# Compressed interaction network on one core: stacked half tiles, a second id buffer, a split first load and new orders

## The chip, the core and the metric

The kernel runs on one core of one Trainium2 chip. The metric is the device time of one execution in microseconds; the time of a kernel is the median over its runs. Engines are named as in the profile: PE (matrix products; PEld loads its weights), DVE (vector), ACT (scalar), POOL (GpSimd) and SP (issues transfers).

## What is computed

2048 samples have 39 ids each. Every id picks a row of 16 numbers from its table, which gives e with shape (2048, 39, 16). Three layers follow; x0 is e, and xk begins as e:

```python
z = einsum('bhd,bkd,hks->bsd', x0, xk, W) + b     # s = 128
z = relu(z)
# layers 0 and 1: xk of the next layer is z[:, :64], the other half goes to the output
# layer 2: all 128 go to the output
logit = sum(concat(outputs), axis=-1)              # sum over d
```

The 256 sums and 16 dense features pass through a small network (272 to 512 to 256 to 1). All in float32.

## The kernel before, in words

**Tiles.** 128 samples form a block (16 blocks). The 16 values of d are worked off in 4 steps of 4, so one step has 512 columns (4 values of d times 128 samples), and there are 64 steps. The contraction over pairs (h, k) is cut into tiles of 128 pairs: 7 for layer 0 (pairs folded by symmetry, 117 rows, one of them 78) and 20 each for layers 1 and 2. A tile is one product x0*xk made by DVE for 512 columns, then multiplied by its weights on PE and added up in PSUM (`acc`, one bank for each layer). In layers 1 and 2 the 20th tile has only 64 pairs: its lower 64 weight rows are zero.

**Pairs and kinds.** DVE makes two tiles in one instruction. A pair is of one of three kinds. F: PE multiplies in float32 (two matmul instructions for a tile). P and D: the product is split in a high and a low part, and PE takes three faster passes for a tile, high by low weights and high by high weights (part h), and low by high weights (part l). ACT makes the high parts; the low parts are made by POOL (kind P, product in SBUF) or by DVE (kind D, product `zD` in PSUM, one buffer).

**Orders written out by hand.** A step has four segments: "0" (layer 0 of the following step), "H" (the first seven pairs of layer 2), "1" (layer 1 of the following step), "T" (the last three pairs of layer 2). `VECTOR` gives DVE's order in each; a letter is a multiply, `l` the low part of the oldest D pair that still lacks one. `TENSOR` gives PE's order of parts: `1l2` is the low part of pair 2 of segment "1". `SCALAR_AT` and `POOL_AT` hang other work of ACT and POOL on a place (segment, how many high or low parts stand before it). `maps0` and `maps1` (function `maps`) read a finished layer 0 or 1 from PSUM and write xk of the next layer; DVE's segment "1" waits for `maps0`, its "H" for `maps1`. `RF` to `RDL` are numbers of buffers.

**Embeddings.** POOL gathers the 39 fields of the next block with one indirect transfer each (`gather`); `SLOTS` says how many follow each of the 36 low parts that POOL makes in a block. When all have landed, ACT lays them side by side (`embD`), PE transposes them in two halves, ACT copies these to SBUF (`half0`, `half1`, function `transposed`), SP writes them to a scratch in DRAM in five copies (`write_x0`), and from there SP loads the tiles: `rep` and `rot` (`load_rot`, layer 0), `bcA` and `bcB` (`load_bcA`, `load_bcB`, layers 1 and 2). In a block's third step SP's order is: three `bcB` loads, the ids of the next block but one, the first scratch write, then `rep` and `rot` of the next block. The ids have one buffer, `ids_sb`; SP reloads it when the gathers of a block have landed, and POOL waits for that load in the same step.

Of the kernel before, what the change touches and what calls it, by code (L numbers as in the profile page):

```python
# [5 lines left out]
F32 = mybir.dt.float32  # L6
# [5 lines left out]
P = 128  # L12
FIELDS = 39
# [23 lines left out]
    "0": "PFPF",  # L37
    "H": "DPlDPlDFFl",
    "1": "PDPFlFDPlDPFl",
# [11 lines left out]
SCALAR_AT = {  # L51
    "top2": ("H", 3),
    "top3": ("1", 4),
    "embD": ("1", 0),
    "top1": ("1", 5),
    "maps2": ("H", 2),
    "maps0": ("H", 5),
    "maps1": ("0", 1),
    "rep": ("T", 0),
    "half0": ("1", 2),  # L60
    "half1": ("1", 7),
    "dense": ("H", 2),
}
# [35 lines left out]
def tiles_of(seg, pos):  # L99

    return 1 if seg == "0" and pos == 3 else 2

# [6 lines left out]
def build(nc, ins, y_out):  # L109
# [3 lines left out]
    with ExitStack() as ctx:  # L113
# [27 lines left out]
        bias, bt1, bt2, wt3 = columns[:, 0:3], columns[:, 3:7], columns[:, 7:9], columns[:, 9:11]  # L141
        ids_sb = sb("ids_sb", [P, FIELDS], I32)
        emb = sb("emb", [P, FIELDS, D])
# [41 lines left out]
        s_ids = sem("s_ids_in")  # L185
        s_early = sem("s_first_fields_gathered")
# [6 lines left out]
        s_rot = sem("s_rot_in")  # L193
        s_rep_in = sem("s_rep_in")
# [143 lines left out]
        def _(sp):  # L338
            def load_ids(b):
                sp.dma_start(ids_sb[:, :], ins["ids"][bass.ds(b * P, P), :]).then_inc(s_ids, 16)  # L340
# [7 lines left out]
            def load_rot(b, k):  # L348
                col = b * BCOLS + k * CHUNK
                for j in range(SHIFTS):  # L350
                    sp.dma_start(rep[j * FIELDS:(j + 1) * FIELDS, :],
                                 x0_rows(j, col, [[PITCH, FIELDS], [1, CHUNK]])).then_inc(s_rep_in, 16)
                sp.dma_start(rot[:, :, :], x0_rows(1, col, [[PITCH, P], [SHIFTS * PITCH, TILES0], [1, CHUNK]])
                             ).then_inc(s_rot, 16)
# [9 lines left out]
            def load_bcB(b, k, q):  # L364
                sp.dma_start(bcB[:, GROUP * q:GROUP * (q + 1), :],
                             x0_rows(5 * (q + 2), b * BCOLS + k * CHUNK,
                                     [[PITCH, P], [11 * PITCH, GROUP], [1, CHUNK]])).then_inc(s_bcB[q], 16)
# [24 lines left out]

            sp.wait_ge(s_trout, 1)
            write_chunk(0, 0, 0)
            sp.wait_ge(s_early, 16 * EARLY_FIELDS)
            sp.wait_ge(s_gather, gathered(0))
            load_ids(1)
# [14 lines left out]
            def body(b):  # L412
                for k in range(STEPS):
# [11 lines left out]
                    if k == 0:  # L425

                        wait_count(sp, s_tr, 3 * b + 2)
                        load_dense(b)
                    if k == 2 and not last(b):
                        sp.wait_ge(s_gather, gathered(b + 1))  # L430
                        load_ids(b + 2)
# [26 lines left out]
        def _(pool):  # L458
            nc.gpsimd.memset(ident[:, :], 0.0).then_inc(s_id0, 1)
# [10 lines left out]
            def low(st, seg, i):  # L470
# [4 lines left out]
                wait_count(pool, s_usedP, st.count("P", n + 1 - RPL))  # L475
                nc.gpsimd.tensor_tensor(loP[:rows, n % RPL, :, :], zP[:rows, n % RPZ, :, :],  # L476
# [13 lines left out]
            pool.wait_ge(s_ids, 16)  # L490
            for f in range(FIELDS):
                gather(f, s_early if f < EARLY_FIELDS else s_gather)
            pool.wait_ge(s_ids, 32)
            pool.wait_ge(s_embD, 1)
            for f in range(AHEAD_FIELDS):
                gather(f)
# [4 lines left out]
            def body(b):  # L501
# [216 lines left out]
        def _(dve):  # L718
# [31 lines left out]
            def low(st, seg, i):  # L750
# [4 lines left out]
                rows = P if LAYER[seg] else ROWS0  # L755
                nc.vector.tensor_tensor(loD[:rows, n % RDL, :, :], zD[:rows, :, :],  # L756
# [244 lines left out]
```

## Time and profile before

| | |
|---|---|
| median of 3 runs | 2474.1 us (2473.74 to 2474.35) |
| profiled execution: its time | 2475.11 us |
| profiled execution: its span | 2473.3 us |
| PE busy | 2387.6 us, 97% |
| DVE busy | 2266.7 us, 92% |
| POOL busy | 2138.0 us, 86% |
| ACT busy | 1460.1 us, 59% |
| granted PE clock, mean | 0.996 |

The span is from the first to the last instruction of the profiled execution. Busy time counts the engine's instructions; transfers that POOL issues count as POOL's time, the pauses between them don't. Waits and the chain of work give for each idle stretch what ended it. A step of the kernel takes some 37 us, and its place can be found in a timeline by DVE's first product of layer 0, `zP<-rot`.

### The profile page before, as it was taken

The numbers are of one execution on the slowest core, as the hardware profiler recorded it, in microseconds if no ns is written. First come the engines' busy times: TensorE is split into PE (matmuls) and PEld (weight loads), VectorE is DVE, ScalarE is ACT, GpSimd is POOL, SyncE is SP. The second block draws the span as 40 slices with busy tenths as digits, with TensorE's granted clock in tenths as the row PEclk, the third lists the DMA queues.
The fourth block names the chain that finished last, engine by engine and source line by source line (L and its number), as shares of the span: only waits on it lengthen the run. The fifth ranks groups of instructions, "written<-read, shape, count | busy, mean of one in ns | idle before, by whom it ended". The sixth has DMA issues, their size and how long they took to land.

```text
span 2473.3 us, 32883 instructions
## 1 busy us (share of the span) xinstructions
PE 2387.6 (97%) x8972; PEld 1625.0 (66%) x8972; DVE 2266.7 (92%) x2004; ACT 1460.1 (59%) x1738; POOL 2138.0 (86%) x1379
## 2 busy tenths in 40 slices
PE   0899999999999999999999999999999999999999
PEld 0566666666666666666666666666666666666666
DVE  1799999999999989999998999999999999999996
ACT  1456565565656556565665656656565665656664
POOL 6789898889898888999888988898899889988864
PEclk9999999999999999999999999999999999999999
DMA  3856665675756756765665756756765666856751
GB/s 89 290 181 220 228 221 192 192 230 182 260 193 202 230 173 212 239 206 186 211 226 180 251 182 201 240 178 223 236 197 191 211 224 190 264 172 200 241 177 38
DMA packets 277470, 504.67 MB, mean 204 GB/s; under 512 B 24736, under 2 KB 35504, under 8 KB 277184
## 3 DMA queue, kind: packets, MB, share of 16 engines
q1 hardware_dynamic: 256960, 499.02, 61.5%
q0 software_dynamic: 20480, 5.28, 1.9%
q8 instruction: 14, 0.23, 0.0%
q14 instruction: 16, 0.13, 0.0%
HBM read 478.66 MB, written 25.57 MB: 204 GB/s over the span
## 4 chain that ended last, share of the span: by engine, by line
PE 89%; POOL 6%; issue 3%; DMA 1%; DVE 1%; ACT 0%; POOLq 0%; SPq 0%; ACTq 0%
PE acc L829 85%; POOL emb L466 3%; POOL loP L476 3%; PE misc L869 1%; PE misc L877 1%; PE misc L870 1%; PE misc L838 1%; PE misc L884 0%; DMA rot<-x_scratch 0%; DVE zP L744 0%; DMA x_scratch<-x0T 0%; ACT hiD L590 0%; DVE zD L748 0%; DVE loD L756 0%; DMA emb<-in_tbl,ids_sb 0%
## 5 line engine op out<-in xcount | busy, mean ns | idle before, releaser
L476 POOL TENSOR_TENSOR loP<-zP,hiP 128x1024 fp32r<-128x1024 f32 (+1 forms) x576 | 1375.5, 2399 | 132.6 <-PE acc L829 95.3
L829 PE MATMUL acc<-zF,wF 128*128 128x512 f32 (+2 forms) x1920 | 902.6, 595 | 0.0
L585 ACT ACTIVATE hiP<-zP 128x1024 fp32r<-128x1024 f32 (+1 forms) x576 | 609.5, 1058 | 347.7 <-DVE zP L744 236.0
L590 ACT ACTIVATE hiD<-zD 128x1024 fp32r<-128x1024 f32 x448 | 460.0, 1027 | 535.0 <-DVE zD L748 319.2
L466 POOL DMA_INDIRECT emb<-in_tbl,ids_sb x640 | 608.8, 951 | 177.5 <-issue 148.7
L756 DVE TENSOR_TENSOR loD<-zD,hiD 128x1024 fp32r<-128x1024 f32 x448 | 547.8, 1223 | 74.7 <-ACT hiD L590 68.9
L829 PEld LDWEIGHTS acc<-zF,wF 128*128 128x128 f32 (+2 forms) x1920 | 361.6, 190 | 285.3 <-issue 247.8
L829 PE MATMUL acc<-hiP,wL 128*128 128x512 f32 (+1 forms) x1152 | 529.7, 460 | 3.5 <-ACT hiP L585 3.5
L829 PE MATMUL acc<-hiP,wH 128*128 128x512 f32 (+1 forms) x1152 | 453.9, 394 | 0.0
L829 PE MATMUL acc<-loP,wH 128*128 128x512 f32 (+1 forms) x1152 | 407.3, 435 | 13.0 <-POOL loP L476 12.7
L829 PE MATMUL acc<-hiD,wL 128*128 128x512 f32 x896 | 405.0, 452 | 4.4 <-ACT hiD L590 4.4
L829 PE MATMUL acc<-hiD,wH 128*128 128x512 f32 x896 | 352.2, 393 | 0.0
L829 PEld LDWEIGHTS acc<-loP,wH 128*128 128x128 f32 (+1 forms) x1152 | 213.4, 188 | 118.0 <-issue 55.6
L829 PE MATMUL acc<-loD,wH 128*128 128x512 f32 x896 | 282.9, 397 | 0.0
L829 PEld LDWEIGHTS acc<-hiP,wL 128*128 128x128 f32 (+1 forms) x1152 | 217.0, 188 | 90.1 <-issue 42.9
L829 PEld LDWEIGHTS acc<-hiP,wH 128*128 128x128 f32 (+1 forms) x1152 | 217.6, 189 | 87.5 <-issue 45.7
L748 DVE TENSOR_TENSOR zD<-bcB,xk 128x1024 f32<-128x1024 f32 x192 | 235.2, 1225 | 8.4 <-ACT xk L604 4.0
L829 PEld LDWEIGHTS acc<-hiD,wL 128*128 128x128 f32 x896 | 169.4, 189 | 69.7 <-issue 31.0
L829 PEld LDWEIGHTS acc<-hiD,wH 128*128 128x128 f32 x896 | 169.6, 189 | 62.4 <-issue 30.2
L744 DVE TENSOR_TENSOR zP<-rot,rep_or_xk 117x1024 f32<-117x1024 f32 x128 | 155.2, 1213 | 49.5 <-DMA rot<-x_scratch 48.2
L829 PEld LDWEIGHTS acc<-loD,wH 128*128 128x128 f32 x896 | 165.3, 189 | 37.3 <-issue 3.4
L744 DVE TENSOR_TENSOR zP<-bcA,rep_or_xk 128x1024 f32<-128x1024 f32 x128 | 155.5, 1215 | 25.5 <-ACT rep_or_xk L604 25.2
(73 smaller groups left out, 2141.7 us busy)
## 6 DMA issues: line engine op xcount, KB each, us to landing
bcB<-x_scratch SPq DMA_DIRECT2D x192, 1024.0 KB, 5.4
bcA<-x_scratch SPq DMA_DIRECT2D x128, 1024.0 KB
rot<-x_scratch SPq DMA_DIRECT2D x64, 1792.0 KB
x_scratch<-x0T SPq DMA_DIRECT2D x64, 390.0 KB
rep<-x_scratch SPq DMA_DIRECT2D x192, 78.0 KB
emb<-in_tbl,ids_sb POOLq DMA_INDIRECT x640, 2.4
bcA<-in_w_rows SPq DMA_DIRECT2D x2, 1280.0 KB, 9.0
wt<-in_W_top SPq DMA_DIRECT2D x2, 512.0 KB, 11.1
```

The costliest lines, as they stand in the source:

```text
L466: pool.indirect_dma_start(emb[:, field, :], None, ins[f"tbl_{field}"][:, :], bass.IndirectOffsetOnAxis(ap=ids_sb[:, field:field + 1], axis ...
L476: nc.gpsimd.tensor_tensor(loP[:rows, n % RPL, :, :], zP[:rows, n % RPZ, :, :], hiP[:rows, n % RPH, :, :].bitcast(F32), ALU.subtract).then_ ...
L585: nc.scalar.activation(hiP[:rows, n % RPH, :, :], zP[:rows, n % RPZ, :, :], ACT.Copy).then_inc(s_hiP, 1)
L590: nc.scalar.activation(hiD[:rows, n % RDH, :, :], zD[:rows, :, :], ACT.Copy).then_inc(s_hiD, 1)
L744: nc.vector.tensor_tensor(zP[:rows, n % RPZ, 0:tiles, :], x0, xk, ALU.mult).then_inc(s_mulP, 1)
L748: nc.vector.tensor_tensor(zD[:rows, 0:tiles, :], x0, xk, ALU.mult).then_inc(s_mulD, 1)
L756: nc.vector.tensor_tensor(loD[:rows, n % RDL, :, :], zD[:rows, :, :], hiD[:rows, n % RDH, :, :].bitcast(F32), ALU.subtract).then_inc(s_loD, 1)
L829: mm = nc.tensor.matmul(acc[:, layer, :], w, x, start=begin and t == 0, stop=end and t == len(terms) - 1)
L838: t = nc.tensor.transpose(misc[:2 * FIELDS, j * P:(j + 1) * P], embD[:, d:d + 2, :].rearrange("p e f -> p (e f)"), ident[:, :])
L869: nc.tensor.matmul(misc[:, cols], wt1[:, t, cols], zsum[:, t, :], start=(t == 0), stop=False)
L870: mm = nc.tensor.matmul(misc[:, cols], wt1d[:, cols], denseT[:, :], start=False, stop=True)
L877: mm = nc.tensor.matmul(misc[:, m * P:(m + 1) * P], wt2[:, t, m * P:(m + 1) * P], h1[:, t, :], start=(t == 0), stop=(t == 3))
```

## The change

- The half tile of layers 1 and 2, before in a pair of kind F, lies now in a pair of kind D. Its 64 product rows are made twice (rows 0 to 63 and 64 to 127, from a load that repeats 64 rows). ACT makes the high part of all 128 rows; DVE then puts the low part over rows 64 to 127, and PE needs two passes over "high above low" in place of three. DVE's `low` of such a pair is two instructions of 512 columns, one of them on 64 rows. The numbers of pairs of each kind and of F tiles (15 in a step) stay.
- The ids are loaded into `ids_in` a block earlier, and POOL copies them to `ids_sb` when the gathers have landed.
- The first load of `rot` is two transfers, of 3 and 4 tiles.
- All orders and places are new; `RF` is 4 and `RPL` 3; 13 fields are gathered ahead for block 1 instead of 10.
- The descriptor memory of POOL's transfers (`dynamic_dma_scratch_size`) is 8192 bytes of a partition; where nothing is given it is 16384.
- The third `bcB` load is two transfers, 3 tiles and the repeated half tile.

```diff
 VECTOR = {
-    "0": "PFPF",
-    "H": "DPlDPlDFFl",
-    "1": "PDPFlFDPlDPFl",
+    "0": "PPFF",
+    "H": "DPlDFPlDFl",
+    "1": "PDPFlFDPFlPDl",
     "T": "PDFl",
 }
 TENSOR = (
-    "0h0 top1 top2 0h1 0h3 dense 0l0 Hh0 Hh1 Hh2 Hl0 0h2 0l2 Hl2 Hh3 Hh4 Hh5 Hl1 top3 half0 Hl4 Hh6 "
-    "1h1 1h3 1h0 Hl3 1h4 1h2 1l0 1l1 1h6 1h5 half1 1l5 1l2 1h9 1h7 1l6 1l7 1h8 1l8 Th2 Th0 Tl0 Th1 "
-    "Tl1"
+    "0h0 0h2 top1 0h1 0h3 0l0 top2 Hh0 Hl0 dense Hh1 0l1 Hh3 Hh2 top3 Hh4 Hl2 Hl1 Hh6 half0 1h0 Hh5 "
+    "Hl5 Hl4 1h2 1h3 1l0 1h1 1l1 1h4 1h5 1l5 1h7 1l2 half1 1h8 1h9 1h6 1l6 1l9 Th0 1l8 Th2 Th1 Tl1 "
+    "Tl0"
 ).split()
 SCALAR_AT = {
-    "maps2": ("H", 2),
-    "maps0": ("H", 5),
-    "half0": ("1", 2),
-    "half1": ("1", 7),
+    "half0": ("1", 3),
+    "maps0": ("1", 0),
+    "half1": ("T", 2),
+    "maps2": ("H", 1),
...
 POOL_AT = {
-    "finish2": ("H", 1),
-    "add01": ("H", 0),
-    "add2": ("H", 1),
+    "finish2": ("1", 2),
+    "add01": ("0", 2),
+    "add2": ("1", 4),
 }
-RF, RPZ, RPH, RPL, RDH, RDL = 2, 3, 3, 2, 2, 2
+RF, RPZ, RPH, RPL, RDH, RDL = 4, 3, 3, 3, 2, 2
+FIRST_TILES = 3
-AHEAD_FIELDS = 10
+AHEAD_FIELDS = 13
 SLOTS = [
-    2, 1, 0, 2, 1, 0, 0, 0, 3,
-    2, 0, 1, 2, 4, 1, 0, 0, 2,
-    2, 0, 0, 0, 4, 0, 0, 2, 0,
-    1, 2, 1, 1, 0, 2, 0, 0, 3,
+    1, 3, 0, 2, 1, 0, 0, 0, 5,
+    2, 0, 0, 0, 6, 1, 0, 0, 1,
+    2, 0, 0, 0, 6, 0, 0, 1, 0,
+    0, 3, 0, 0, 0, 2, 0, 0, 3,
 ]
+def stacked(seg, pos):
+    return LAYER[seg] > 0 and slot_of(seg, pos) == TILES // 2 - 1
...
             def load_bcB(b, k, q):
+                row, col = 5 * (q + 2), b * BCOLS + k * CHUNK
+                tiles = GROUP if q < GROUPS_B - 1 else GROUP - 1
+                sp.dma_start(bcB[:, GROUP * q:GROUP * q + tiles, :],
+                             x0_rows(row, col, [[PITCH, P], [11 * PITCH, tiles], [1, CHUNK]])).then_inc(s_bcB[q], 16)
+                if tiles < GROUP:
+                    sp.dma_start(bcB[:, GROUP * q + tiles, :],
+                                 x0_rows(row + 11 * tiles, col, [[0, 2], [PITCH, HALF], [1, CHUNK]])
+                                 ).then_inc(s_bcB[q], 16)
...
+            def copy_ids(b):
+                pool.wait_ge(s_ids, 16 * b + 16)
+                nc.gpsimd.tensor_tensor(ids_sb[:, :], ids_in[:, :], zeros[:, :], ALU.add).then_inc(s_ids_copied, 1)
+                pool.wait_ge(s_ids_copied, b + 1)
...
                     if slot == EARLY_FROM and not last(b):
-                        pool.wait_ge(s_ids, 16 * b + 48)
+                        pool.wait_ge(s_gather, gathered(b + 1))
+                        copy_ids(b + 2)
                         pool.wait_ge(s_embD, b + 2)
...
+                if stacked(seg, PAIRS[seg].index(("D", i))):
+                    nc.vector.tensor_tensor(loD[:, n % RDL, 0, :], zD[:, 0, :],
+                                            hiD[:, n % RDH, 0, :].bitcast(F32), ALU.subtract)
+                    nc.vector.tensor_tensor(hiD[HALF:, n % RDH, 1, :], zD[HALF:, 1, :],
+                                            hiD[HALF:, n % RDH, 1, :].bitcast(F32), ALU.subtract).then_inc(s_loD, 1)
+                    return
...
+                halves = kind != "F" and stacked(seg, pos)
                 terms = [(x[:rows, weight(seg, pos, j)[1], :], z[:, j, :])
-                         for j in range(tiles_of(seg, pos)) for x in weights]
+                         for j in range(1 if halves else tiles_of(seg, pos)) for x in weights]
+                if halves and part == "l":
+                    both = (hiP if kind == "P" else hiD)[:, n % (RPH if kind == "P" else RDH), 1, :]
+                    terms += [(x[:, weight(seg, pos, 1)[1], :], both) for x in (wL, wH)]
...
-    nc = bacc.Bacc("TRN2", target_bir_lowering=False, num_devices=1)
+    nc = bacc.Bacc("TRN2", target_bir_lowering=False, num_devices=1, dynamic_dma_scratch_size=8192)
```

## Rows read from the trace of the kernel before

**Rows 1.** The page: busy time by engine; the chain that ended last.
```profile
PE 2387.6 (97%) x8972; PEld 1625.0 (66%) x8972; DVE 2266.7 (92%) x2004; ACT 1460.1 (59%) x1738; POOL 2138.0 (86%) x1379
PE 89%; POOL 6%; issue 3%; DMA 1%; DVE 1%; ACT 0%; POOLq 0%; SPq 0%; ACTq 0%
```

**Rows 2.** Busy time, one block: stretch, length, PE PEld DVE ACT POOL, clock, DMA.
```profile
1025.16:1172.85 147.69, 147.69 (x559) 100.77 (x558) 141.19 (x126) 90.64 (x107) 132.75 (x86) 1.00 0.66 211
```

**Rows 3.** Timeline of PE: start, duration (us), instruction.
```profile
1004.70 0.39 PE L829 MATMUL acc<-hiD,wL 128*128 128x512 f32 x1
1004.92 0.39 PE L829 MATMUL acc<-hiD,wH 128*128 128x512 f32 x1
```

**Rows 4.** Timeline of DVE: first product of a step and last op before the next.
```profile
1099.47 1.22 DVE L744 TENSOR_TENSOR zP<-rot,rep_or_xk 117x1024 f32<-117x1024 f32 x1
...
2401.30 1.21 DVE L744 TENSOR_TENSOR zP<-rot,rep_or_xk 117x1024 f32<-117x1024 f32 x1
...
2435.56 1.22 DVE L756 TENSOR_TENSOR loD<-zD,hiD 128x1024 fp32r<-128x1024 f32 x1
```

**Rows 5.** Timeline of DVE and ACT: half tile; a D pair, its high and low parts.
```profile
1028.55 0.68 DVE L741 TENSOR_TENSOR zF<-rot,rep_or_xk 78x512 f32<-78x512 f32 x1
1029.14 1.22 DVE L748 TENSOR_TENSOR zD<-bcB,xk 128x1024 f32<-128x1024 f32 x1
...
1032.81 1.23 DVE L748 TENSOR_TENSOR zD<-bcB,xk 128x1024 f32<-128x1024 f32 x1
1033.95 1.21 DVE L744 TENSOR_TENSOR zP<-bcB,xk 128x1024 f32<-128x1024 f32 x1
1034.08 1.02 ACT L590 ACTIVATE hiD<-zD 128x1024 fp32r<-128x1024 f32 x1 [0.92 <-DVE zD L748]
1035.13 1.23 DVE L756 TENSOR_TENSOR loD<-zD,hiD 128x1024 fp32r<-128x1024 f32 x1
```

**Rows 6.** Waits of DVE: total us, times, longest.
```profile
DVE loD L756 <- ACT hiD L590: 68.9, 63, 3.3
```

**Rows 7.** Timeline of ACT in a block's third step (begins 1063.84).
```profile
1077.80 1.33 ACT L604 ACTIVATE rep_or_xk<-acc,columns 64x512 f32<-64x512 f32 x2 [0.29 <-PE acc L829]
1079.86 1.36 ACT L626 ACTIVATE embD<-emb 128x624 f32<-128x624 f32 x1
1083.06 0.58 ACT L633 ACTIVATE x0T<-misc 78x512 f32<-78x512 f32 x1
```

**Rows 8.** Timeline of SP's queue in the same step: scratch write, loads of layer 0.
```profile
1083.81 0.92 SPq L371 DMA_DIRECT2D x_scratch<-x0T  x2
1089.96 1.38 SPq L351 DMA_DIRECT2D rep<-x_scratch  x3
1091.44 0.42 SPq L353 DMA_DIRECT2D rot<-x_scratch  x1
```

**Rows 9.** Timeline of POOL: gathers after a long pause; groups, 451.1 to 882.2.
```profile
451.17 0.96 POOL L466 DMA_INDIRECT emb<-in_tbl,ids_sb  x1 [3.29 <-issue]
882.28 0.94 POOL L466 DMA_INDIRECT emb<-in_tbl,ids_sb  x1 [5.70 <-issue]
2173.63 0.94 POOL L466 DMA_INDIRECT emb<-in_tbl,ids_sb  x1 [3.17 <-PE acc L829]
...
L466 POOL DMA_INDIRECT emb<-in_tbl,ids_sb x113 | 107.4, 951 | 28.9 <-issue 25.9 <-PE acc L829 0.6
```

**Rows 10.** Waits of PE: total us, times, longest.
```profile
PE acc L829 <- POOL loP L476: 12.7, 10, 3.4
```

**Rows 11.** Timeline at the start: first product, first matmul, end of layer 0.
```profile
69.05 1.22 DVE L744 TENSOR_TENSOR zP<-rot,rep_or_xk 117x1024 f32<-117x1024 f32 x1 [47.23 <-DMA rot<-x_scratch]
71.48 0.79 PE L829 MATMUL acc<-hiP,wL 117*128 117x512 f32 x1 [3.55 <-ACT hiP L585]
79.88 2.39 PE L850 MATMUL misc<-ident 128*128 128x128 f32 x20
```

**Rows 12.** Groups of POOL by form: a small addition.
```profile
L542 POOL TENSOR_TENSOR zsum<-sum 128x128 f32<-128x128 f32 x16 | 7.4, 460 | 1.3
```

More of the change, by code:

```diff
@@ L185, in build @@
         s_ids = sem("s_ids_in")
+        s_ids_copied = sem("s_ids_copied")
+        s_zeros = sem("s_zeros_ready")
         s_early = sem("s_first_fields_gathered")
@@ L193, in build @@
         s_rot = sem("s_rot_in")
+        s_rot_first = sem("s_first_rot_tiles_in")
         s_rep_in = sem("s_rep_in")
@@ L339, in load_ids @@
             def load_ids(b):
-                sp.dma_start(ids_sb[:, :], ins["ids"][bass.ds(b * P, P), :]).then_inc(s_ids, 16)
+                sp.dma_start(ids_in[:, :], ins["ids"][bass.ds(b * P, P), :]).then_inc(s_ids, 16)
             def load_dense(b):
@@ L352, in load_rot @@
                                  x0_rows(j, col, [[PITCH, FIELDS], [1, CHUNK]])).then_inc(s_rep_in, 16)
-                sp.dma_start(rot[:, :, :], x0_rows(1, col, [[PITCH, P], [SHIFTS * PITCH, TILES0], [1, CHUNK]])
-                             ).then_inc(s_rot, 16)
+                tiles = TILES0
+                if first(b) and k == 0:
+                    tiles = TILES0 - FIRST_TILES
+                    sp.dma_start(rot[:, :FIRST_TILES, :], x0_rows(1, col, [[PITCH, P], [SHIFTS * PITCH, FIRST_TILES],
+                                                                          [1, CHUNK]])).then_inc(s_rot_first, 16)
+                sp.dma_start(rot[:, TILES0 - tiles:, :], x0_rows(1 + SHIFTS * (TILES0 - tiles), col, [
+                    [PITCH, P], [SHIFTS * PITCH, tiles], [1, CHUNK]])).then_inc(s_rot, 16)
             def load_bcA(b, k):
@@ L425, in body @@
                     if k == 0:
+                        if not last(b):
+                            sp.wait_ge(s_ids_copied, b + 2)
+                            load_ids(b + 2)
                         wait_count(sp, s_tr, 3 * b + 2)
@@ L458, in _ @@
         def _(pool):
+            nc.gpsimd.memset(zeros[:, :], 0).then_inc(s_zeros, 1)
+            pool.wait_ge(s_zeros, 1)
             nc.gpsimd.memset(ident[:, :], 0.0).then_inc(s_id0, 1)
@@ L475, in low @@
                 wait_count(pool, s_usedP, st.count("P", n + 1 - RPL))
+                if stacked(seg, PAIRS[seg].index(("P", i))):
+                    nc.gpsimd.tensor_tensor(loP[:, n % RPL, 0, :], zP[:, n % RPZ, 0, :],
+                                            hiP[:, n % RPH, 0, :].bitcast(F32), ALU.subtract)
+                    nc.gpsimd.tensor_tensor(hiP[HALF:, n % RPH, 1, :], zP[HALF:, n % RPZ, 1, :],
+                                            hiP[HALF:, n % RPH, 1, :].bitcast(F32), ALU.subtract).then_inc(s_loP, 1)
+                    return
                 nc.gpsimd.tensor_tensor(loP[:rows, n % RPL, :, :], zP[:rows, n % RPZ, :, :],
@@ L763, in run_segment @@
                 if seg == "0":
-                    dve.wait_ge(s_rot, 16 * c + 16)
+                    if st.steps() < 0:
+                        dve.wait_ge(s_rot_first, 16)
+                    else:
+                        dve.wait_ge(s_rot, 16 * c + 16)
                     dve.wait_ge(s_rep, c + 1)
@@ L776, in run_segment @@
                         continue
+                    if seg == "0" and pos == 1 and st.steps() < 0:
+                        dve.wait_ge(s_rot, 16)
                     if seg == "1" and pos >= DOUBLE and pos % 2 == 0:
-                        dve.wait_ge(s_bcB[(pos - DOUBLE) // 2], 16 * c + 16)
+                        q = (pos - DOUBLE) // 2
+                        dve.wait_ge(s_bcB[q], (16 if q < GROUPS_B - 1 else 32) * (c + 1))
                     multiply(st, seg, pos)
@@ L964, in crossed_weights @@
         tiles = w[(p[:, None] + offset[None, :]) % FIELDS, (p % HALF)[:, None]]
-        tiles[HALF:, TILES - 1] = 0.0
+        tiles[HALF:, TILES - 1] = tiles[:HALF, TILES - 1]
         out[f"w{layer}_rows"] = tiles
```

31 lines of the change are left out of this document (16 added, 15 removed).

## The prediction

> **What bounds the kernel now.** The page comes first: PE is busy for 97% of the span, DVE for 92%, POOL for 86%, and the chain that ended last lies for 89% on PE [rows 1]. Shares over the span hide how close the others are, so the second view is one undisturbed block (four steps): 147.69 us, PE busy in all of it, DVE in 141.2 [rows 2]. PE is the bound by rows, but not by much. DVE's real need is longer than its busy time, because it also waits for the high parts that ACT makes. The step near the end in which nobody holds it up takes from 2401.30 to 2435.56 plus the 1.14 to the next op, 35.40 us [rows 4], 141.6 in a block. So a block has 6.1 us of slack on DVE, 1.5 in a step. DVE's waits for ACT (68.9 us, 63 times [rows 6]) are mostly in steps where PE holds ACT's buffers.
>
> POOL is the third. Its 132.8 us in a block [rows 2] leave out the idle time before its gathers, 28.9 us for 113 of them [rows 9], 10 for a block's 39; it has about 5 us to spare. Where it hasn't, PE shows it: 12.7 us of waiting for low parts, in ten places [rows 10].
>
> **The change, part by part.**
>
> *Passes.* The kinds are as many as before, so PE's saving is one pass for the half tile of each of layers 1 and 2: two in a step, 128 in all. Passes start 0.22 to 0.23 us apart [rows 3]; the block would shrink by 8 x 0.228 = 1.8 us, to 145.9, and the run by 29 us, if PE stayed the bound.
>
> *DVE's order.* Here I see the cost. In the old order every D has a product behind it before its `l`. In the new one segment "1" ends with "D l". The rows of a D pair give the price: ACT starts the high part 1.27 us after the product's start, takes 1.02, and the low part starts at 2.32 [rows 5]. One op in between covers 1.14 of it; with none, DVE stands still for 1.18 us in every step. It is the stacked pair, so its low part is also two ops of 0.60 each (a 512-column op is followed 0.59 us later [rows 5]) instead of one of 1.14: 0.06 for each of two pairs, 0.12. The last D of "H" is now followed by F and l alone. After the last high part of "H", `maps0` needs its 1.33 us [rows 7] before "1" may start: from the D's start 2.30 + 0.08 + 1.33 = 3.71, where DVE comes after 1.14 + 1.18 + 1.20 = 3.52; 0.2 more. Against that one "D P l" (0.05 to 0.15 of waiting) and one "l D" (1.26 apart instead of 1.14) fall away, -0.2. Sum: 35.40 + 1.18 + 0.12 + 0.2 - 0.2 = 36.70 in a step, 146.8 in a block. That is over PE's 145.9. So DVE becomes the bound, and of the 1.8 us in a block 0.9 stay. From the start to the tail there are 15.5 blocks: -14 us. What would cover the 1.18 is gone by the order itself; if PE holds DVE up on top (in the step with `top1`), a block loses again up to 0.7. Bounds: -29 and 0.
>
> *The late load of layer 0.* In the third step of a block the chain embD, transpose, x0T, scratch write, `rot`, first product was already tight: x0T was copied at 1083.06, the write issued at 1083.81, `rot` at 1091.44, and the product that needs it started at 1099.47 [rows 4, 7, 8], 35.63 after the step's begin, where a free step takes 35.4 to 35.5. The new order puts `half0` behind three high parts of "1" instead of two, and behind `dense`. From the step's begin: last D of "H" at 12.3, its high part done at 14.6, `maps0` with its output half 2.1, embD 1.2, dense 0.2, three high parts 3.1: 21.1 against 19.2. 1.9 later, while the product is due 1.2 later (36.7 for 35.5): with a margin of about 0.2 DVE waits 0.5 us in a block, 15 times, +7.5 us. Bounds 0 (DVE late anyway) and 1.7 a block.
>
> *Gathers.* POOL stops at some gathers for no semaphore of the program: before those at 451.17, 882.28 and 2173.63 it pauses 3.29, 5.70 and 3.17 us, and between two of them lie exactly 113 gathers [rows 9]; two more lie between. Gathers 146, 259, 372, 485 and 598 of the 640 are hit. A fixed count that no loop of the kernel has looks like a ring that is full and must drain. The change halves the memory for it (16384 to 8192 bytes), so I expect the pause every 56 gathers, ten times instead of five. The Trainium skill's page SBUF — State Buffer (section SBUF size: 192, 224, or 256?) puts the ring of these transfers into that memory, and DMA: Bandwidth & Descriptors (The descriptor swizzle) counts nine descriptors for each engine in a transfer to 128 partitions; 16384 bytes hold 1024 of 16 bytes, and 1024/9 is 113, which the trace agrees with; by that rule half the memory gives 56. What a pause costs depends on its place. With the same phase (33 + 56n) the new `SLOTS`, which bundles gathers into 15 runs for 20, put three of the ten inside a run, where earlier gathers are still in flight, one behind a single low part, and six behind a long break with nothing to drain. Three at 4 us and one at 2.5 are 15 us of POOL; with RPL at 3 I charge 10. The five of before cost some 3 each, 15 (rows 10 has most of it). So -5. Bounds: -15 (all covered) and +25 (ten at the mean of the three rows, 4.05, in full).
>
> *Ids.* POOL's wait for the ids goes, a copy comes (under 0.46 us, the time of a larger addition [rows 12]); POOL has the slack, 0. At the start the copy lies on the path: +0.4.
>
> *Start.* Three tiles of `rot` land before seven, so the first product starts before 69.05, at best by 3.5 us. But the next product waits for the other four tiles, and PE's second part (`0h2`) needs the third product. PE ended layer 0 at 79.88 [rows 11]; I take 1.4 us off, with the copy 1. Bounds -3 and +0.7. With 13 fields ahead POOL is less late in the first block, where PE waited about 4 us for it: -2 (0 to -4).
>
> **Sum.** -14 + 7.5 - 5 - 1 - 2 = -14.5 on the profiled execution's 2475.1 us (span 2473.3 and 1.8 around it): 2460.6. The median of the runs is 1.0 lower: 2459.6; I say 2460.
>
> **Rivals.**
>
> *A: PE stays the bound.* Then all 29 us come, with the same 5, 1 and 2 at gathers and start: 2475.1 - 37 - 1 = 2437. For it: PE was busy in all of the block. Against: the 36.70, which no buffer shortens, as a wait in DVE's own order. It would need the high part to come 0.5 us earlier.
>
> *B: slower, by the drains.* Ten pauses of which most fall into runs, because the phase isn't as I assume, at a time when POOL has half the slack in front of a faster PE. At 4.05 each in full they cost 40 instead of 10: 2460 + 30 = 2490; at the old rate of 3 each, 2480. It decides from 2.5 us a pause on. I name 2484. For it: a burst of six gathers (0.95 each and the idle time before them, [rows 9]) puts POOL some 7 us behind already. Against: RPL 3, and the place of the pauses.
>
> *C: no change, by the late load.* If the scratch write comes late by more than I think, DVE waits 1.7 us a block instead of 0.5: +18, 2478; at 1.3 it is 2472. I name 2474. The Trainium skill's DMA: Bandwidth & Descriptors (Why a DMA increments its semaphore by 16 and not by 1) says that a copy is spread over as many engines as divide its slowest dimension; that of the repeated half tile is 2, so two engines would carry it, and the write behind it would wait for them. No row here shows such a copy; by that rule C is the case.
>
> **How the numbers follow.** My forecast 0.42, with its own range 2452 to 2468; A 0.13; B 0.22; C 0.23. A measurement of this kernel tells about 0.2%, 5 us, from no change: faster means under 2469, slower over 2479. Faster: nearly all of mine, A and a quarter of C, 0.57, less 0.05 for costs that I haven't seen: 0.52. Slower: B and a fifth of C, 0.27. The range goes from near A to B's middle, 2440 to 2486.
>
> **What would show it.** In the profile after, in DVE's timeline: an idle of about 1.2 us before the last `loD` of segment "1", in each step; steps near 36.7; PE busy about 99% in a block, waiting for high parts. If PE is busy in all of a block of 145.9, my main step is wrong and A right. Pauses of 3 us or more on POOL should be 56 gathers apart, or the ring is not what I think; if they cost PE over 20 us, B. First products of a block's last step that wait for `rot` show the late load; over 1 us each, C.

## The result, and the profile after

The changed kernel takes 2486.7 us (median of 5 runs, 2485.15 to 2488.46); the kernel before took 2474.1 us in the same series (2472.62 to 2474.84). The ratio is 1.0053, with a 95% interval of 1.0041 to 1.0065: slower by 12.6 us, where 2460 was predicted. The profiled execution took 2485.15 us, its span is 2483.3.

The page of the kernel after, busy time by engine and the chain that ended last [rows 1]:

```profile
PE 2375.8 (96%) x8844; PEld 1592.8 (64%) x8844; DVE 2285.7 (92%) x2132; ACT 1457.4 (59%) x1738; POOL 2135.4 (86%) x1396
PE 33%; DVE 23%; issue 17%; ACT 9%; POOL 8%; DMA 8%; SPq 1%; DVEq 1%; ACTq 0%; POOLq 0%
```

PE has 128 matmuls fewer (8844 for 8972), as planned. But the chain lies on PE for 33% only, where it was 89%. "Issue" and DVE have taken its place. So the bound has moved. One block shows it [rows 2]; stretch, length, busy time of PE, PEld, DVE, ACT, POOL, clock, DMA:

```profile
934.41:1083.32 148.91, 147.48 (x551) 98.78 (x550) 142.36 (x134) 90.47 (x108) 132.60 (x86) 1.00 0.67 210
```

The block is 1.22 us longer than the one before, and PE is no longer busy in all of it (99%). What DVE waited for in the whole execution (us in total, times, longest) [rows 6]:

```profile
DVE loD L794 <- ACT hiD L627: 72.2, 66, 2.1
DVE zP L781 <- DMA rot<-x_scratch: 50.1, 5, 44.8
DVE zP L781 <- ACT rep_or_xk L641: 11.8, 17, 5.6
DVE zP L781 <- DMA bcB<-x_scratch: 7.5, 13, 0.9
```

Before, the 68.9 us of waiting for high parts stood before several low parts, 38 us of them in the same one of the four steps of a block. Now nearly all of the 72.2 are one wait in one place, 1.09 us in each step. DVE's timeline over the end of segment "1" (start, duration, instruction, idle time before it and its cause) [rows 4, 5], and below it two begins of a step early in the run:

```profile
1019.35 1.22 DVE L785 TENSOR_TENSOR zD<-bcB,rep_or_xk 128x1024 f32<-128x1024 f32 x1
1021.67 0.69 DVE L794 TENSOR_TENSOR loD<-zD,hiD 128x512 fp32r<-128x512 f32 x1 [1.09 <-ACT hiD L627]
1022.37 0.69 DVE L796 TENSOR_TENSOR hiD<-zD,hiD 64x512 fp32r<-64x512 f32 x1
1023.10 1.22 DVE L781 TENSOR_TENSOR zP<-bcA,xk 128x1024 f32<-128x1024 f32 x1
```
```profile
133.92 1.21 DVE L781 TENSOR_TENSOR zP<-rot,rep_or_xk 117x1024 f32<-117x1024 f32 x1
...
170.76 1.21 DVE L781 TENSOR_TENSOR zP<-rot,rep_or_xk 117x1024 f32<-117x1024 f32 x1
```

From the D product to its low part 2.32 us pass, as in [rows 5], now with nothing between. The two short instructions start 0.70 apart, and the next product 0.73 after the second. The step from 133.92 to 170.76 takes 36.84 us, and six others of the run take no more than 0.04 longer: that is a step in which DVE waits for nothing outside its own order. The four steps from 953.08 on take 37.48, 37.14, 37.25 and 36.99. The step of 37.14, which the expectations below take for DVE's own, has 0.28 of other waits in it: 0.16 for a high part after "D P", 0.12 for `maps0`.

The place where DVE waits for `maps0` is the end of "H". First DVE from the last D product of "H" to the first product of "1", then ACT in the same stretch:

```profile
1003.03 1.23 DVE L785 TENSOR_TENSOR zD<-bcB,xk 128x1024 f32<-128x1024 f32 x1
...
1006.90 1.22 DVE L781 TENSOR_TENSOR zP<-bcA,rep_or_xk 128x1024 f32<-128x1024 f32 x1
```
```profile
1004.29 1.03 ACT L627 ACTIVATE hiD<-zD 128x1024 fp32r<-128x1024 f32 x1 [1.34 <-DVE zD L785]
1005.35 1.32 ACT L641 ACTIVATE rep_or_xk<-acc,columns 64x512 f32<-64x512 f32 x2
```

`maps0` (the second line of ACT) starts 0.03 after the high part ends, and DVE goes on 0.23 after `maps0` ends: 3.87 in all. Where DVE isn't held by it, this stretch takes 3.75.

The load of the repeated half tile: two stretches of one step, the first within the wide `bcB` loads, the second after the other engines have finished (columns as in the block above, the last two are DMA share and GB/s):

```profile
1149.00:1150.00 1.00, 1.00 (x6) 0.84 (x5) 1.00 (x2) 0.89 (x1) 0.84 (x2) 1.00 1.04 406
1166.00:1169.00 3.00, 3.00 (x11) 1.83 (x10) 3.00 (x4) 0.67 (x2) 2.84 (x5) 1.00 0.13 51
```

0.13 of 16 engines is two, which move 51 GB/s where the wide load moves 406. Whether what they still move is the half tile or the loads issued behind it, the trace doesn't say.

### The profile page after: what moved, and what is told of

It reads as the page before. It is cut to its first block, busy times and chain, and to the rows that moved or that the text cites. A ratio compares the mean times of both kernels' runs of the same rounds, so it can differ in the third digit from the quotient of the medians.

```text
span 2483.3 us, 33032 instructions
## 1 busy us (share of the span) xinstructions
PE 2375.8 (96%) x8844; PEld 1592.8 (64%) x8844; DVE 2285.7 (92%) x2132; ACT 1457.4 (59%) x1738; POOL 2135.4 (86%) x1396
## 4 chain that ended last, share of the span: by engine, by line
PE 33%; DVE 23%; issue 17%; ACT 9%; POOL 8%; DMA 8%; SPq 1%; DVEq 1%; ACTq 0%; POOLq 0%
PE acc L884 29%; DVE zD L785 6%; DVE zP L781 6%; DVE loD L799 5%; POOL emb L488 4%; DVE zF L778 4%; DMA bcB<-x_scratch 3%; POOL loP L504 3%; ACT hiD L627 3%; ACT hiP L622 3%; DMA x_scratch<-x0T 2%; DMA rot<-x_scratch 2%; DVE hiD L796 2%; PE misc L924 1%; ACT xk L641 1%
## 5 line engine op out<-in xcount | busy, mean ns | idle before, releaser
L504 POOL TENSOR_TENSOR loP<-zP,hiP 128x1024 fp32r<-128x1024 f32 (+1 forms) x576 | 1370.5, 2397 | 150.7 <-ACT hiP L622 146.8
L884 PE MATMUL acc<-hiP,wL 128*128 128x512 f32 (+1 forms) x1152 | 495.4, 430 | 18.6 <-ACT hiP L622 17.8
L884 PE MATMUL acc<-loP,wH 128*128 128x512 f32 (+1 forms) x1152 | 435.7, 459 | 22.8 <-POOL loP L504 21.1
L884 PE MATMUL acc<-hiD,wL 128*128 128x512 f32 x896 | 430.9, 481 | 0.0
L799 DVE TENSOR_TENSOR loD<-zD,hiD 128x1024 fp32r<-128x1024 f32 x320 | 390.1, 1219 | 7.4 <-ACT hiD L627 4.5
L884 PE MATMUL acc<-loD,wH 128*128 128x512 f32 x768 | 249.3, 392 | 0.0
L781 DVE TENSOR_TENSOR zP<-rot,rep_or_xk 117x1024 f32<-117x1024 f32 x128 | 150.2, 1213 | 50.6 <-DMA rot<-x_scratch 50.1
L884 PEld LDWEIGHTS acc<-loD,wH 128*128 128x128 f32 x768 | 144.3, 188 | 32.5
```

The costliest lines, as they stand in the source:

```text
L781: nc.vector.tensor_tensor(zP[:rows, n % RPZ, 0:tiles, :], x0, xk, ALU.mult).then_inc(s_mulP, 1)
L884: mm = nc.tensor.matmul(acc[:, layer, :], w, x, start=begin and t == 0, stop=end and t == len(terms) - 1)
```

## The experiments

Theory 1 is what the rows above suggest: DVE's own step became longer than PE's need, because a low part was put right behind its product, and because the two short instructions of a stacked low part cost more than I took. The rivals: PE's passes count after all; the bursts of gathers or the smaller ring; a transfer that comes late.

**Is it the place of the low part?** The last low part of segment "1" moves behind the next segment's first product, nothing else.

```diff
-    "1": "PDPFlFDPFlPDl",
-    "T": "PDFl",
+    "1": "PDPFlFDPFlPD",
+    "T": "PlDFl",
...
```

> The changed kernel with one edit: the low part of the last D pair of segment "1" is made behind the first product of "T" (DVE: ... P D | P l D F l), so that a product lies between it and its D. Theory 1 (DVE's own order is the bound: steps of 37.14 us, of which 1.1 are the idle time before that low part): the idle time goes, DVE needs about 36.05 in a step, and PE with 145.9 a block is the bound again; blocks of about 146.2 instead of 148.9, 15.5 of them, so about 2487 - 42 = 2445 us. Theory 2 (the pauses of POOL's gathers and the waits for POOL set the time): DVE's idle time only moves, 2487 within 5.

Measured 2467.7 us, ratio to before 0.9977 (0.9968 to 0.9986); 19 less than the kernel after. The place is a cause, but 23 us of the expected 42 are missing. The waits of DVE say where they went:

```profile
DVE zP L781 <- POOL loP L504: 48.8, 31, 4.7
...
DVE loD L794 <- ACT hiD L627: 11.5, 17, 2.1
```

The wait for high parts is down from 72.2 to 11.5, and that for POOL's low parts has grown from 5.8 us to 48.8. POOL's and DVE's timelines in one such step (four of six gathers left out):

```profile
1040.50 2.38 POOL L504 TENSOR_TENSOR loP<-zP,hiP 128x1024 fp32r<-128x1024 f32 x1 [0.39 <-ACT hiP L622]
1043.04 0.96 POOL L488 DMA_INDIRECT emb<-in_tbl,ids_sb  x1 [0.16 <-issue]
...
1049.30 0.94 POOL L488 DMA_INDIRECT emb<-in_tbl,ids_sb  x1 [0.30 <-issue]
1050.27 2.39 POOL L504 TENSOR_TENSOR loP<-zP,hiP 128x1024 fp32r<-128x1024 f32 x1
...
1052.69 1.22 DVE L781 TENSOR_TENSOR zP<-bcA,xk 128x1024 f32<-128x1024 f32 x1 [0.92 <-POOL loP L504]
```

Six gathers hold the low part back from 1043 to 1050; the product that needs the third `zP` buffer waits for it.

**Does stacking itself pay?** `stacked` gives False everywhere, the lower weight rows are zero again: three passes, one low instruction of 1024 columns; all the new orders stay.

> The changed kernel with the stacking alone undone: the half tile's D pair has one low part of 1024 columns on DVE and six passes on PE; orders, loads, buffers and ids as changed. Theory 1 (DVE is the bound, and the two short ops of a stacked low part cost 1.42 where one took 1.14): DVE falls by 0.56 to 36.6 a step, 146.3 a block; PE rises by 1.8 to 147.7 and is the bound: about 2470 us, faster than with the stacking. Rival (PE's passes still count): 128 passes of 0.228 come back, 2487 + 29 = 2516.

Measured 2479.13 us, 1.0022 (1.0013 to 1.0031); 7.5 less than after. Eight passes a block more, and yet faster: in the kernel after, the passes that stacking saves are worth less than DVE's longer low parts cost. The gain is smaller than expected because it ends at PE, which is the bound again. The chain that ended last, and a block:

```profile
PE 84%; POOL 8%; issue 4%; DVE 2%; ACT 1%; DMA 1%; SPq 0%; POOLq 0%; DVEq 0%; ACTq 0%
954.12:1102.38 148.26, 148.06 (x558) 100.67 (x558) 140.71 (x124) 90.38 (x107) 132.80 (x87) 1.00 0.67 211
```

The block is 0.6 us longer than the 147.7 that were expected of PE; over 15.5 blocks that is the 9 us between 2479 and 2470.

**The load of the repeated half tile.** In two transfers of 64 rows for one that repeats them.

```diff
-                    sp.dma_start(bcB[:, GROUP * q + tiles, :],
-                                 x0_rows(row + 11 * tiles, col, [[0, 2], [PITCH, HALF], [1, CHUNK]])
+                    for h in range(2):
+                        sp.dma_start(bcB[h * HALF:(h + 1) * HALF, GROUP * q + tiles, :],
+                                     x0_rows(row + 11 * tiles, col, [[PITCH, HALF], [1, CHUNK]])
...
```

> The changed kernel with the repeated half tile loaded by two transfers of 64 rows each instead of one with a repeated outer dimension of 2. If that one transfer runs on few engines and is late (DVE waits for bcB 13 times, 7.5 us in all): the waits go, about 2479 us. If its place in the queue, not its spread, makes it late: no change, 2487 within 3.

Measured 2477.26 us, 1.0012 (1.0003 to 1.0021), 9.4 less than after; DVE's waits for `bcB` are gone. The stretch in which two engines ran alone in the kernel after is empty here; this is what comes after the last loads, which end at about 1163.

```profile
1163.00:1166.00 3.00, 3.00 (x12) 1.78 (x11) 3.00 (x3) 1.06 (x1) 2.92 (x3) 1.00 0.02 7
```

**The ring alone, in the kernel before.** `dynamic_dma_scratch_size=8192` added to the kernel before.

> The kernel before with the descriptor memory of POOL's transfers at 8192 bytes instead of 16384, nothing else. Ring theory: pauses at gathers 33 + 56n instead of 33 + 113n; four of the ten fall inside a run of gathers (201, 369, 481, 537) and three behind a single low part (89, 425, 593), where it was three and two of five before: about 4 us more, 2478. Rival (the smaller ring is the reason that the changed kernel is slower): the whole 12 us, 2486. If the memory has nothing to do with the pauses: they stay 113 apart, 2474.

Measured 2480.08 us, 1.0025 (1.0015 to 1.0034), 6.5 more. The long pauses stand before gathers 89, 201, 369, 481, 537 and 593, all of them of the form 33 + 56n; before the other four places of that form there is none. The longest:

```profile
656.46 0.94 POOL L466 DMA_INDIRECT emb<-in_tbl,ids_sb  x1 [7.22 <-issue]
```

That is more than the 4 us of the ring theory and half of the rival's 12: in the kernel before, the smaller ring doesn't make up the whole difference.

**The price of the two short instructions.** DVE makes the low part of a stacked pair in one instruction, as for any other pair.

```diff
-                if stacked(seg, PAIRS[seg].index(("D", i))):
-                    nc.vector.tensor_tensor(loD[:, n % RDL, 0, :], zD[:, 0, :],
...
-                    return
```

> The kernel after, but DVE makes the low part of a stacked pair in one instruction of 1024 columns, as it does for every other D pair. Left out by this: the low part of the 64 stacked rows (PE adds the high part of these rows twice). Theory 1 (the mis-sized term: the pair of 512-column instructions occupies DVE for 0.70 + 0.72 us, not 2 x 0.60; one of 1024 takes 1.14; two stacked pairs in a step): DVE's step falls by 2 x 0.29 = 0.58 us, from some 37.2 to 36.6, that is 36 us over 62 steps if nothing else holds; PE's own need (36.5) and the waits for the repeated half tile take some back: 2450 to 2462. Theory 2 (the two instructions lie in DVE's idle time and the orders are what counts): within 8 us of the kernel after, 2479 or more.

Measured 2470.83 us, 0.9991 (0.9982 to 1.0000): 16 less than after, where 25 to 37 were expected and the rival allowed 8. The second step of a block, 37.14 in the kernel after, takes 36.84, so 0.30 is won in a step and not 0.58. Segment "1" gives all of its share: from its last D product to the next segment it is 3.46 us for 3.74. Layer 2 gives nothing. Its timeline at the end of "H":

```profile
1036.69 1.23 DVE L785 TENSOR_TENSOR zD<-bcB,xk 128x1024 f32<-128x1024 f32 x1
...
1040.85 1.22 DVE L781 TENSOR_TENSOR zP<-bcA,rep_or_xk 128x1024 f32<-128x1024 f32 x1 [0.57 <-ACT rep_or_xk L641]
```

The time saved there turns into a wait for `maps0`: from the D product to the first product of "1" the median is 3.88 us with one instruction and 3.87 with two, in the kernel after.

**Why are they so slow?** Two forms of the pair in one kernel.

```diff
...
+                    if seg == "1":
+                        nc.vector.tensor_tensor(loD[:, n % RDL, 0, :], zD[:, 0, :], ...)
+                        nc.vector.tensor_tensor(loD[:, n % RDL, 1, :], zD[:, 1, :], ...).then_inc(s_loD, 1)
+                    else:
+                        nc.vector.tensor_tensor(hiD[HALF:, n % RDH, 1, :], zD[HALF:, 1, :], ...)
+                        nc.vector.tensor_tensor(loD[:, n % RDL, 0, :], zD[:, 0, :], ...).then_inc(s_loD, 1)
```

> One look at the spacing of DVE's instructions, not at the time. In segment 1 the second instruction of the stacked low part works on all 128 rows and writes the spare half of loD, in place of rows 64 to 127 of hiD (the low part of these rows is left out there); in layer 2 the two instructions of the pair change places. Theory a (an instruction that begins at row 64 doesn't overlap with its neighbours): in segment 1 the second instruction starts 0.60 to 0.62 us after the first and the next one as long after it, 1.2 in all; in layer 2 it stays 1.42. Theory b (short subtractions of two SBUF tiles don't overlap at all): 1.4 in both. Theory c (the write in place, onto the tile that is read, costs): segment 1 falls to 1.2, and in layer 2 the pair is longer on the side of the in-place instruction.

DVE's timeline, first the pair of layer 2, then that of segment "1":

```profile
1002.91 0.69 DVE L800 TENSOR_TENSOR hiD<-zD,hiD 64x512 fp32r<-64x512 f32 x1
1003.62 0.69 DVE L802 TENSOR_TENSOR loD<-zD,hiD 128x512 fp32r<-128x512 f32 x1
...
1019.17 0.69 DVE L795 TENSOR_TENSOR loD<-zD,hiD 128x512 fp32r<-128x512 f32 x1 [1.09 <-ACT hiD L627]
1019.78 0.68 DVE L797 TENSOR_TENSOR loD<-zD,hiD 128x512 fp32r<-128x512 f32 x1
1020.38 1.21 DVE L781 TENSOR_TENSOR zP<-bcA,xk 128x1024 f32<-128x1024 f32 x1
```

On 128 rows the pair takes 0.61 + 0.60 = 1.21; an instruction starts some 0.08 us before the one ahead of it ends. The one on rows 64 to 127 is followed only after 0.71, for a duration of 0.69. Theory b falls: short subtractions do overlap. Theories a and c can't be told apart by these rows, since the instruction at row 64 is also the one that writes onto the tile it reads. The time of this kernel was 2475.71 us, a single run.

**Rows or place?** The other two combinations in one kernel: in segment "1" rows 64 to 127 into another tile, in layer 2 all rows in place.

> One look at DVE's spacing in the kernel after. In segment 1 the second short instruction of the stacked low part keeps rows 64 to 127 but writes the spare half of loD, not the tile that it reads (the low part of these rows is left out there); in layer 2 it writes in place but over all 128 rows (the high part of rows 0 to 63 is left out there). If the rows cost the overlap: segment 1 stays at 0.70 + 0.72, layer 2 falls to 0.60 between the two. If the write in place costs it: segment 1 falls to 0.61 + 0.60, layer 2 stays at 0.70. If only both together do, both fall.

DVE's timeline, the pair of layer 2, then that of segment "1":

```profile
1006.59 0.69 DVE L794 TENSOR_TENSOR loD<-zD,hiD 128x512 fp32r<-128x512 f32 x1
1007.20 0.68 DVE L800 TENSOR_TENSOR hiD<-zD,hiD 128x512 fp32r<-128x512 f32 x1
...
1022.90 0.69 DVE L794 TENSOR_TENSOR loD<-zD,hiD 128x512 fp32r<-128x512 f32 x1 [1.09 <-ACT hiD L627]
1023.61 0.69 DVE L797 TENSOR_TENSOR loD<-zD,hiD 64x512 fp32r<-64x512 f32 x1
1024.33 1.22 DVE L781 TENSOR_TENSOR zP<-bcA,xk 128x1024 f32<-128x1024 f32 x1
```

In place on all rows 0.61, on rows 64 to 127 into another tile 0.71 and 0.72: the rows do it. The time, 2487.45 us in a single run, is that of the kernel after, as it should be with segment "1" unchanged in length. Every instruction beside the one at row 64 begins at row 0; whether row 64 itself counts, or only that it isn't its neighbours' first row, no run here tells.

**The remedy for this one term.** Low part over rows 0 to 63, high part in rows 64 to 127; nothing else, in the kernel after.

```diff
-                    nc.vector.tensor_tensor(hiD[HALF:, n % RDH, 1, :], zD[HALF:, 1, :],
-                                            hiD[HALF:, n % RDH, 1, :].bitcast(F32), ALU.subtract).then_inc(s_loD, 1)
+                    nc.vector.tensor_tensor(hiD[:HALF, n % RDH, 1, :], zD[:HALF, 1, :],
+                                            hiD[:HALF, n % RDH, 1, :].bitcast(F32), ALU.subtract).then_inc(s_loD, 1)
```

> The kernel after, but the low part of a stacked half tile is written over rows 0 to 63 in place, the high part stays in rows 64 to 127 (the same sum on PE, since both halves have the same weights). If the rows cost the overlap: the pair takes 1.21 us for 1.42, the end of segment 1 goes from 3.74 to 3.52, the step falls by 0.22, 14 us in all: 2471 to 2477. If the write in place costs it: within 3 us of the kernel after, 2484 or more.

Measured 2473.87 us, 1.0001 (0.9992 to 1.0010): 12.8 us less than the kernel after, and no slower than before. It isn't the number of rows, then: 64 rows from row 0 on keep the overlap. The pair of segment "1":

```profile
1022.08 0.69 DVE L794 TENSOR_TENSOR loD<-zD,hiD 128x512 fp32r<-128x512 f32 x1 [1.09 <-ACT hiD L627]
1022.68 0.67 DVE L796 TENSOR_TENSOR hiD<-zD,hiD 64x512 fp32r<-64x512 f32 x1
1023.28 1.20 DVE L781 TENSOR_TENSOR zP<-bcA,xk 128x1024 f32<-128x1024 f32 x1
```

**Do the two repairs add up?** Low part moved and half tile in two transfers.

> Both repairs of the kernel after at once: the low part of the last D of segment 1 behind the first product of T, and the repeated half tile in two transfers of 64 rows. Theory 1 (two separate losses, the one 19 us, the other 9 us, both in DVE's step): they add up, 2457 to 2461. Theory 2 (POOL's low parts are the bound once DVE is freed; that was 49 us of DVE's waits in the run with the first repair alone): the second repair brings under 3 us more, 2465 to 2468.

Measured 2466.62 us, 0.9964 (0.9950 to 0.9977). Theory 2: POOL's low parts hold DVE for 47.4 us, and the second repair brings no more than 1 to 3 us; the intervals with and without it overlap.

**Even places for the gathers**, on top of both repairs.

```diff
 SLOTS = [
-    1, 3, 0, 2, 1, 0, 0, 0, 5,
-    2, 0, 0, 0, 6, 1, 0, 0, 1,
-    2, 0, 0, 0, 6, 0, 0, 1, 0,
-    0, 3, 0, 0, 0, 2, 0, 0, 3,
+    1, 2, 1, 1, 1, 1, 1, 1, 2,
+    1, 1, 1, 1, 2, 1, 1, 1, 2,
+    2, 0, 0, 0, 2, 1, 1, 1, 1,
+    1, 2, 1, 1, 1, 1, 1, 0, 1,
 ]
```

> The kernel with both repairs, and the gathers spread evenly: none to two behind each low part in place of bursts of up to six. Theory 1 (DVE's waits for POOL's low parts come from bursts that POOL can't make up for with three buffers): these waits fall from 49 us to under 10, DVE gets to its own 36.1 us a step, PE with 36.5 is the bound: 2438 to 2448. Theory 2 (POOL is at its limit in the mean, the place of the gathers doesn't matter): as the kernel with both repairs, within 4 us. Of the pauses 56 gathers apart fewer should be dear, since few gathers are in flight at any time.

Measured 2444.54 us, 0.9879 (0.9863 to 0.9895): 22 us for the same number of gathers. Theory 1. A block of it, and DVE's largest wait:

```profile
923.50:1069.87 146.37, 146.10 (x551) 99.22 (x549) 142.34 (x133) 90.55 (x108) 133.66 (x86) 1.00 0.67 213
```
```profile
DVE zP L782 <- DMA rot<-x_scratch: 68.2, 17, 45.2
```

PE is busy again in all but 0.27 us of the block. But the chain that ended last lies on PE for 51% and on DVE for 16%, where in the kernel before it was 89 and 1: the two are about level. The waits for POOL are no longer among DVE's largest, and the late load of layer 0 has come up behind them: 23.0 us in 16 places besides the first product's, 1.4 in a block.

**Which kernel needs the even places?** The same `SLOTS` alone, in the kernel before and in the kernel after.

> The kernel before with the even places for the gathers alone (as in the run of 2444.5 us). Theory 1 (PE is the bound there, its block of 147.69 us has no wait in it, and only the 12.7 us that PE waited for low parts can go): 2462 to 2470. Theory 2 (the gain of the even gathers doesn't need the changed kernel): some 22 us as there, 2450 to 2455.

> The kernel after with the even places for the gathers alone; the stall at the end of segment 1, the pair of 512-column instructions and the load of the repeated half tile stay. Theory 1 (DVE's own step of 37.14 us is the bound, in its own order): blocks stay at 148.5 to 148.9, only the cheaper pauses come back, 2476 to 2483. Theory 2 (the bursts of gathers are what made the kernel slower): 2465 or less.

Measured 2461.52 us, 0.9957 (0.9944 to 0.9971), and 2478.57 us, 1.0033 (1.0021 to 1.0045). Theory 1 in both, the first half a microsecond below its range. A block of the kernel after still takes this long with even gathers, with PE idle for 1.9 us of it:

```profile
1082.04:1230.68 148.64, 146.74 (x551) 99.08 (x550) 142.37 (x134) 90.73 (x108) 133.77 (x86) 1.00 0.67 210
```

So the bursts aren't what made the kernel slower. With even places in both, the changed kernel is 17 us slower than the old one, more than the 12.6 with the places that each had. The bursts are what kept the first repair from paying.

**What is stacking worth where PE is the bound?** The kernel of 2444.5 us without stacking.

> The kernel of 2444.5 us with the stacking undone: three passes for the half tiles, one low instruction of 1024 columns. Theory 1 (PE is the bound there, so the two passes a step count in full: 128 x 0.228 = 29 us, and DVE's shorter low part gives nothing back): 2470 to 2475. Theory 2 (DVE still sets the step, as in the kernel after, where undoing the stacking gave 7.5 us): 2436 to 2446.

Measured 2456.86 us, 0.9944 (0.9930 to 0.9957). Without stacking PE is the bound there (91% of the chain), so theory 1 has the sign, but the ratios differ by 0.65% only, 16 us of 29. A block:

```profile
923.21:1070.80 147.59, 147.59 (x558) 100.80 (x557) 140.86 (x125) 90.36 (x108) 133.73 (x86) 1.00 0.67 212
```

With 8 passes less, 147.59 would be 145.77; the stacked one takes 146.37. So 0.6 of the 1.8 us are lost once PE's need has fallen to the level of DVE's. That it is DVE's longer low parts and the late load that take them back is argued, not shown.

**The ring in the best kernel.** 16384 bytes again, `RF` 2 for 4 to make room.

> The kernel of 2444.5 us with 16384 bytes for the descriptors of POOL's transfers in place of 8192; to make room for it RF is 2 in place of 4. Theory 1 (the pause comes when the ring is full): long pauses at gathers 146, 259, 372, 485 and 598 in place of 89, 145, 369, 481, 537 and 593, and 2 to 6 us less; two buffers for F pairs cost nothing, since PE takes them soon: 2438 to 2443. Theory 2 (with gathers spread evenly little is in flight and the pauses cost nothing, or the two buffers of F make DVE wait): 2444 or more.

Measured 2438.80 us, 0.9863 (0.9848 to 0.9878). The pauses moved to gathers 146, 259, 372, 485 and 598, as in the kernel before, and are short, 0.85 to 2.79 us, where the kernel with 8192 bytes had six of 2.74 to 4.20. The first:

```profile
442.28 0.95 POOL L489 DMA_INDIRECT emb<-in_tbl,ids_sb  x1 [2.79 <-issue]
```

The intervals of this and of the kernel with 8192 bytes overlap, so that the difference (5.7 us by the medians, 4 by the ratios) is the ring's is not certain; the places of the pauses are.

**All repairs together.** The kernel of 2438.8 us with the low part over rows 0 to 63.

> The kernel of 2438.8 us with the low part of a stacked half tile over rows 0 to 63. If the rows cost the overlap DVE gains 0.2 to 0.4 us a step, but PE is the bound there with 0.6 us of waiting in a block, so at most 9 us come and I expect 2 to 5: 2433 to 2437. If the write in place costs it: no change, 2438 or more.

Measured 2436.20 us, 0.9843 (0.9830 to 0.9857), the fastest of all: 1.6% faster than before, 2.0% than after. The step from the run without this edit, 2.6 us by the medians and 5 by the ratios, has the size expected, but the intervals overlap.

## Why the prediction was wrong, step by step

**What bounds the kernel: right.** DVE becomes the bound in the changed kernel, by the "D l" at the end of segment "1". From the D product to its low part 2.32 us pass, as I had taken from [rows 5]; the 1.18 of standing still and the 1.09 of idle time are the same wait, counted from the next possible start and from the instruction's end. Moving the low part takes it away. PE is busy for 99% of a block, as I had said.

**DVE's step: the term that failed.** The prediction had 36.70 for a step and 146.8 for a block of DVE. A step with nothing in it but DVE's own order takes 36.84, and a block 148.9. Two things went wrong, the price of an instruction and waits that I had at nothing.

*The order: 0.14 in a step.* The end of segment "1", from the last D product to the next segment, was taken as 1.14 + 1.18 + 1.20 = 3.52 and is 3.74. All of that is the pair of short instructions: 0.70 + 0.73 where I had 2 x 0.60. I took 0.59 from a half-tile product of layer 0 [rows 5], which begins at row 0; the instruction of this pair begins at row 64. The runs with the pair on all rows, and on rows 0 to 63, give the 3.52, and the second of them the 13 us. The end of "H" has the other pair and takes 3.75 by the order alone where I had 3.71. That is +0.22 and +0.04; the rest of my sum was 0.12 too high.

*The waits: 1.5 us in a block.* At the end of "H" DVE waits for `maps0` beyond the 3.75: 0.12 in two of the four steps, since DVE goes on 0.23 after `maps0` ends, which I had put at nothing, and 0.4 in a third, where `maps0` starts 0.28 after the high part because it waits for PE's last pass of layer 0. That is 0.65 in a block. The repeated half tile is 0.6 in a block. A high part in one step (0.16) and the step's end in another (0.1) make the rest.

The bound was wrong as well: I let DVE's order cost at most what PE's passes save ("-29 and 0"), though nothing keeps a step of DVE from being longer than the old step of PE. The kernel after lies 13 us beyond it.

**Passes: right, and worth nothing here.** 128 fewer; undoing the stacking made this kernel faster. The 29 us were the price with PE as the bound, and 16 of them are to be had there.

**The late load of layer 0: small here.** I charged 7.5 us; DVE's waits for `rot` from the third step on are 0.4 in 2 places, as a slower DVE is late itself (my lower bound). The mechanism is real: in the run with both repairs and even places, with a faster DVE, it is 1.4 us in a block.

**Gathers: right.** The pauses stand before gathers 201, 369 and 425, three inside runs, as many as I had said; they take 2.49, 4.77 and 4.17 us. Before the other seven places there is none, not even the one behind a single low part. The blocks with them are 1.8, 5.0 and 3.7 us longer than their neighbours, 10.5 in all, against 15 by the same count for the five of the kernel before; I charged 10 for 15. The same ring in the kernel before costs 6.5 us, where six of its ten places show a pause. The Trainium skill's pages SBUF — State Buffer (SBUF size: 192, 224, or 256?), which places the ring in that memory, and DMA: Bandwidth & Descriptors (The descriptor swizzle), which counts the descriptors, gave the estimates of 113 and 56. The traces agree with both, at either size in either kernel: no pause over 0.7 us that the profile puts down to "issue" stands before another gather. No run gives the kernel after the larger ring back, so what the ring costs there is told by these blocks alone.

**Start: about 1 us of the 3.** The first product starts at 66.31 for 69.05 [rows 11], but the second waits 1.65 for the other four tiles, and the next step waits 3.21 for its own `rot` and begins at 97.06 for 96.45. I had -1 for the start and -2 for the 13 fields gathered ahead. In the first block PE waits 3.0 us for POOL's low parts, 3.8 before, and the next block begins at 207.60 for 208.82. The tail, from the last step's first product of layer 0, is 2.6 us shorter (69.4 for 72.0); I had nothing there, and no run says why.

**Rivals.** A (PE stays the bound) is far off. B was right in the sign, and its 2484 is near the time by luck: its cause, the drains, costs less than before. C named the right load in the wrong place. By the Trainium skill's DMA: Bandwidth & Descriptors (Why a DMA increments its semaphore by 16 and not by 1) two engines would carry the repeated half tile, and the trace agrees (0.13 of 16 is busy at the end, and 0.02 once the load is made as two copies of 64 rows). I expected the scratch write behind it to be late; it is the half tile itself that DVE waits for, 7.5 us by the waits and 9.4 by the run without it. I priced this at 0 in my forecast, beside the "by that rule C is the case" that I had written down.

So 25 of the error of 27 us lie in the blocks: 148.9 for the 146.8 + 0.5 that I had is 1.6 x 15.5. What is shown by taking it away is the pair with its starting row (13 us) and the half tile (9 us, in place of the 7.5 that I had charged to `rot`). The waits for `maps0` are some 10 us by the rows, 0.65 x 15.5; no run takes them away alone. The rest of my sum for DVE, too high by 0.12 in a step, hid 7 us of this: that was luck.

## What to carry to other kernels

When a change lets the bound pass to another engine, write down that engine's order instruction by instruction and price each by a row of the same form, starting row included; a saving on the old bound can then be worth nothing, and the loss isn't bounded by it. Count the time from the end of what an engine waits for to its next start, too. An engine that is third in line decides what a repair brings: even spacing of POOL's gathers was worth 10 us in the old kernel, 5 to 8 in the changed one (where the intervals overlap a little) and 22 once DVE had been freed. Look at the number of engines that a small repeated load runs on before counting it as hidden.

## What the runs showed of the hardware

- A DVE instruction of 512 columns that begins at row 64, between instructions that begin at row 0, doesn't overlap with its neighbours: it starts 0.70 us after one of the same length and is followed after 0.71 to 0.73. One on rows 0 to 63 or 0 to 127 starts after 0.61 and is followed after 0.60, whether it writes in place or not (in place on 0 to 63, both ways on 0 to 127). That is 0.2 us for each such instruction. The one in segment "1", once in a step, cost 13 us in this kernel; the one in layer 2 lies for the most part in the shadow of the wait for `maps0`.
- Behind a copy that reads 64 rows twice, two of 16 engines went on alone, at 51 GB/s for 406 in a wide load; with two copies of 64 rows they didn't.
- The long pauses of POOL's gathers stand 56 gathers apart, or a multiple of it, with 8192 bytes and 113 with 16384, counted on from gather 33 in every kernel here whose pauses are told. They take 0.8 to 7.2 us; the longest stood inside a run of gathers. With 8192 bytes, four to seven of the ten places showed none.
